# An attention and mixture-of-experts kernel: the second chunk's preprocessing, the gates and the expert weights are placed elsewhere

## The diff under test

- The sync engine loads W1, W2 and the bias in 17 pieces (16 of 128 x 512 f32, and the bias), each behind the shift of one of the tiles 5 to 21, rather than as three loads between the shifts of chunks 0 and 1.
- The first tile's queries and second tile's front come ahead of parts of the second chunk's preprocessing on TensorE, VectorE and ScalarE. The second chunk's transposes, and ScalarE's copy of them, come after step (0, 0). TensorE waits for that copy in `front_qk` of tile 4 and in the first `t_gate`.
- The gates are cut in five parts, behind the steps of tiles 0 to 4; the memsets and copies that the routing needs go with the last part. The two gate sizes are done one after the other and share one buffer.
- GpSimd's four powers for the two chunks are no longer in one loop: the last comes after `silu(0, 0)`.

```diff
--- before.py
+++ after.py
@@ -404,12 +404,19 @@
 
             for b in range(B):
                 shift(0, b)
-            sp.dma_start(b2_bc[:, :], b2.rearrange("e d -> (e d)").partition_broadcast(P)).then_inc(s["wb"], 16)
-            sp.dma_start(w1T[:, :], W1T).then_inc(s["ww"], 16)
-            sp.dma_start(w2T[:, :], W2T).then_inc(s["ww"], 16)
+            def expert_weights(i):
+
+                at = slice(i % E * HID, (i % E + 1) * HID)
+                if i < 2 * E:
+                    sp.dma_start((w1T, w2T)[i // E][:, at], (W1T, W2T)[i // E][:, at]).then_inc(s["ww"], 16)
+                else:
+                    sp.dma_start(b2_bc[:, :], b2.rearrange("e d -> (e d)").partition_broadcast(P)).then_inc(s["wb"], 16)
+
             for c in range(1, NC):
                 for b in range(B):
                     shift(c, b)
+                    if 1 <= c * B + b - B <= 2 * E + 1:
+                        expert_weights(c * B + b - B - 1)
 
             def fetch(t):
                 r = sp.value_load(meta_i[0:1, 0, t:t + 1], min_val=0, max_val=XROWS - P)
@@ -577,17 +584,17 @@
 
             first_z(0)
             exponential(0)
+            queries(0, 0)
             values(0, 0)
-            for c in range(1, AHEAD):
-                first_z(c)
+            exponential(1)
             for b in range(B):
                 take_rest(b)
-            queries(0, 0)
-            exponential(1)
             keys(0)
             for c in range(NC):
                 for b in range(B):
                     step(c, b)
+                    if c == 0 and b == 0:
+                        first_z(1)
             outputs_T(NT - 1)
             take_h(NC - 2)
             normalise(NT - 1)
@@ -654,10 +661,13 @@
             pool.memset(kp[0:1, :, :], 0.0).then_inc(s["half_ok"], 1)
             pool.memset(euler[:, :], math.e).then_inc(s["half_ok"], 1)
             pool.wait_ge(s["half_ok"], 4)
-            for c in range(AHEAD):
-                for v_ready, r_ready in (("a_ve", "a_rs"), ("a_ve2", "a_rs2")):
-                    pool.wait_ge(s[v_ready], c + 1)
-                    pool.tensor_tensor(rstd[:, c, :], ve[:, c, :], half[:, :], ALU.pow).then_inc(s[r_ready], 1)
+            def first_power(c, v_ready, r_ready):
+                pool.wait_ge(s[v_ready], c + 1)
+                pool.tensor_tensor(rstd[:, c, :], ve[:, c, :], half[:, :], ALU.pow).then_inc(s[r_ready], 1)
+
+            first_power(0, "a_ve", "a_rs")
+            first_power(0, "a_ve2", "a_rs2")
+            first_power(1, "a_ve", "a_rs")
 
             def keys(n):
                 until(pool, s["rk"], n + 1)
@@ -769,6 +779,7 @@
 
             keys(0)
             silu(0, 0)
+            first_power(1, "a_ve2", "a_rs2")
             keys(1)
             for c in range(NC):
                 for b in range(B):
@@ -890,7 +901,6 @@
 
             dve.wait_ge(s["x_in1"], 16)
             layernorm_sums(1, lambda b: x_all[:, 4 + b, :], "a_st", "a_mv", "a_ve")
-            first_norm(1, sq)
 
             def front1(n, b):
                 until(dve, s["pqk"], n + 1)
@@ -1002,34 +1012,52 @@
                 if b == (2 if last else 3) and routed(c):
                     settle(c - BEHIND)
 
-            def gates():
...
+            def gate_sizes(i, tmp, size, done):
+
+                m = mod[:, :, i * D:(i + 1) * D]
+                dve.tensor_scalar(tmp[:, :, :], m, 0.0, 2.0, ALU.is_ge, ALU.mult).then_inc(s["mg"], 1)
+                dve.scalar_tensor_tensor(size[:, :, :], m, -1.0, m, ALU.mult, ALU.max).then_inc(s["mg"], 1)
+                dve.wait_ge(s["mg"], done + 2)
+                dve.tensor_scalar_max(size[:, :, :], size[:, :, :], 0.25).then_inc(s["mg"], 1)
+                dve.wait_ge(s["mg"], done + 3)
+                dve.scalar_tensor_tensor(m, tmp[:, :, :], -1.0, size[:, :, :], ALU.add, ALU.mult).then_inc(s["mg"], 1)
+                dve.wait_ge(s["mg"], done + 4)
+
+            def gates(n):
+
+                if n == 0:
+                    dve.wait_ge(s["w_wo"], 16)
+                    dve.tensor_scalar_mul(wo_sb[:, :, :], wo_sb[:, :, :], 0.5).then_inc(s["mg"], 1)
+                    dve.wait_ge(s["mcb"], B)
+                    gate_sizes(2, ya, sq, 1)
+                if n == 1:
+                    dve.wait_ge(s["w_out"], 16)
+                    for i, dst in enumerate((grow, move)):
+                        for lo in (0, 2):
+                            dve.tensor_tensor(dst[:, lo:lo + 2, 1, :], mod[:, 2 - lo:4 - lo, 2 * D:3 * D],
+                                              ow_bc[:, i, :].unsqueeze(1).to_broadcast([P, 2, D]), ALU.mult).then_inc(s["mg"], 1)
+                    dve.wait_ge(s["mg"], 9)
+                if n == 2:
+                    m = mod[:, :, 4 * D:5 * D]
+                    dve.tensor_scalar_add(m, m, 1.0).then_inc(s["mg"], 1)
+                    dve.wait_ge(s["mg"], 10)
+                    for i, dst in enumerate((grow, move)):
+                        dve.tensor_copy(dst[:, 3:4, 0, :], mod[:, 0:1, (4 - i) * D:(5 - i) * D]).then_inc(s["mg"], 1)
+                        dve.tensor_copy(dst[:, 0:3, 0, :], mod[:, 1:4, (4 - i) * D:(5 - i) * D]).then_inc(s["mg"], 1)
+                    dve.tensor_scalar_mul(dlam[:, :], ident, cst[:, C_LAM:C_LAM + 1]).then_inc(s["dl"], 1)
+                    dve.wait_ge(s["mg"], 14)
+                if n == 3:
+                    gate_sizes(5, yb, sq, 14)
+                if n == 4:
+                    dve.memset(count[:, :], 0.0).then_inc(s["init"], 1)
+                    dve.tensor_copy(ids[:, :, :].rearrange("p b c -> p (b c)"), cst[:, C_ROW:C_ROW + 2 * B]).then_inc(s["init"], 1)
+                    dve.tensor_copy(tri[:, :], cst[:, C_TRI:C_TRI + P]).then_inc(s["init"], 1)
+                    dve.tensor_copy(one[:, :], cst[:, C_ONE:C_ONE + P]).then_inc(s["init"], 1)
+                    dve.memset(pad[:, 0:D + 1], 0.0).then_inc(s["init"], 1)
+                    dve.tensor_copy(pad[:, D + 1:].bitcast(I32), cst[:, C_PAD:C_PAD + 1]).then_inc(s["init"], 1)
+                    dve.memset(pad_i[:, :], E * REGION).then_inc(s["init"], 1)
+                    dve.memset(base[:, SEG:], float(E * REGION)).then_inc(s["init"], 1)
+                    dve.wait_ge(s["init"], 10)
 
             def statistics(n):
                 made = {"x": "n_x", "y": "yc", "z": "n_af"}
@@ -1115,40 +1143,29 @@
 
             dve.wait_ge(s["g1"], 2)
             front1(0, 0)
+            first_norm(1, sq)
+            front2(0, 0)
+            front1(1, 1)
+            queries(0, 0)
             modulate_chunk(1, sq)
-            front2(0, 0)
             own = cst[:, C_BM:C_BM + 2 * HV].rearrange("p (h w) -> p h w", w=VW)[:, :, DH]
             dve.wait_ge(s["sigR"], 4)
             dve.tensor_tensor(epsk[:, :], own[:, 0:HD], deps[:, 0:HD], ALU.mult).then_inc(s["eps"], 1)
             for n in range(B):
                 dve.tensor_tensor(state[:, old_state(n), HD:, DH], own[:, HD:], deps[:, HD:], ALU.mult).then_inc(s["eps"], 1)
+            front3(0, 0)
+            front2(1, 1)
+            second_norm(1, sq)
             for i, dst in enumerate((grow, move)):
                 dve.tensor_copy(dst[:, :, 2, :], mod[:, :, (1 - i) * D:(2 - i) * D]).then_inc(s["init"], 1)
-            second_norm(1, sq)
-            dve.memset(count[:, :], 0.0).then_inc(s["init"], 1)
-            dve.tensor_copy(ids[:, :, :].rearrange("p b c -> p (b c)"), cst[:, C_ROW:C_ROW + 2 * B]).then_inc(s["init"], 1)
-            dve.tensor_copy(tri[:, :], cst[:, C_TRI:C_TRI + P]).then_inc(s["init"], 1)
-            dve.tensor_copy(one[:, :], cst[:, C_ONE:C_ONE + P]).then_inc(s["init"], 1)
-            queries(0, 0)
-            front1(1, 1)
-            front3(0, 0)
-            front2(1, 1)
             dve.wait_ge(s["x_in2"], 16 * (NC - AHEAD))
             dve.wait_ge(s["w_mask"], 16)
-            dve.wait_ge(s["init"], 6)
+            dve.wait_ge(s["init"], 2)
             for c in range(NC):
                 for b in range(B):
                     step(c, b)
-                    if c == 0 and b == 0:
-                        dve.wait_ge(s["mcb"], B)
-                        dve.wait_ge(s["a_zT"], AHEAD)
-                        gates()
-                        dve.tensor_scalar_mul(dlam[:, :], ident, cst[:, C_LAM:C_LAM + 1]).then_inc(s["dl"], 1)
-                        dve.memset(pad[:, 0:D + 1], 0.0).then_inc(s["init"], 1)
-                        dve.tensor_copy(pad[:, D + 1:].bitcast(I32), cst[:, C_PAD:C_PAD + 1]).then_inc(s["init"], 1)
-                        dve.memset(pad_i[:, :], E * REGION).then_inc(s["init"], 1)
-                        dve.memset(base[:, SEG:], float(E * REGION)).then_inc(s["init"], 1)
-                        dve.wait_ge(s["mg"], 18)
+                    if c == 0 or b == 0 and c == 1:
+                        gates(c * B + b)
 
             tau = cst[0:1, C_TAU:C_TAU + FT]
 
@@ -1303,7 +1320,7 @@
             statistics(NT)
             dve.wait_ge(s["meta"], 1)
             dve.wait_ge(s["wb"], 16)
```

(14 more changed lines are left out.)

## The computation

```python
mod = (_silu(L0_c) @ L0_wmod).reshape(L0_c.shape[0], 6, 1, -1)
sa, ca, ga, sb, cb, gb = (mod[:, i] for i in range(6))
ga = (2 * (ga >= 0) - 1) * jnp.maximum(jnp.abs(ga), 0.25)
gb = (2 * (gb >= 0) - 1) * jnp.maximum(jnp.abs(gb), 0.25)
h = _layernorm(x) * (1 + ca) + sa
x = x + ga * attn(h)
h = _layernorm(x) * (1 + cb) + sb
x = x + gb * ffn(h)
# attn: v, p = split(_ln(x) @ W_in); q, k = softmax over each head's 16 of _ln(x) @ Wq + bq, @ Wk + bk
#       k = (1 - smear) * k + smear * (k of the token before)
#       attn = tril(q k^T * decay mask), normalised by its row sums; out = _ln(silu(p) * (attn v) @ W_out)
# ffn:  top 2 of 8 experts by x @ Wg^T; each expert gelu(x W1 + b1) W2 + b2, summed with softmax weights
```

## The kernel as it stood

| | |
|---|---|
| time, median of 3 (us) | 552.99 (549.95 to 552.99) |
| profiled execution, its own time (us) | 553.12 |
| its span (us) | 551.3 |
| PE busy (us, share) | 462.4 (84%) |
| PEld busy | 350.8 (64%) |
| DVE busy | 396.8 (72%) |
| ACT busy | 300.2 (54%) |
| POOL busy | 350.7 (64%) |

### One profiled run, no edit

One profiled execution on the slowest core, in us unless ns is written; L12 is line 12 of the kernel. 1 busy time (PEld: TensorE's weight loads), 2 busy tenths in 40 slices (PEclk: granted clock), 3 DMA queues, 4 the chain that ended last, 5 costly groups with the idle time before them and its releaser, 6 DMA issues.

```text
span 551.3 us, 14833 instructions
## 1 busy us (share of the span) xinstructions
PE 462.4 (84%) x4187; PEld 350.8 (64%) x4187; DVE 396.8 (72%) x1345; ACT 300.2 (54%) x872; POOL 350.7 (64%) x493
## 2 busy tenths in 40 slices
PE   5367794999999999999989998766899989998780
PEld 3134452666666666666666655555899879998780
DVE  7848754888897887887787787585757765555567
ACT  1143352777776756767657656424655545555440
POOL 1223362777778988988988888775745674444440
PEclk9579796999999999999999999776999999999985
DMA  9200071000001001010010110012222342223726
GB/s 305 64 10 20 10 291 74 11 21 11 21 13 30 25 22 34 26 36 25 21 35 26 30 31 26 29 36 69 65 72 62 90 105 66 70 75 91 236 68 188
DMA packets 33646, 35.03 MB, mean 64 GB/s; under 512 B 6189, under 2 KB 29200, under 8 KB 33184
## 3 DMA queue, kind: packets, MB, share of 16 engines
q1 hardware_dynamic: 26080, 20.39, 12.8%
q0 software_dynamic: 4320, 8.47, 4.6%
q10 hardware_dynamic: 3168, 5.23, 3.0%
HBM read 18.72 MB, written 11.61 MB: 55 GB/s over the span
## 4 chain that ended last, share of the span: by engine, by line
PE 47%; POOL 14%; DVE 14%; DMA 12%; issue 9%; ACT 2%; SPq 1%; DVEq 1%; POOLq 0%; ACTq 0%
PE SS L1599 7%; POOL expert_in L725 5%; PE O L1457 4%; DMA expert_out<-kp,state 4%; PE O L1610 4%; PE M L1610 3%; DMA state<-expert_in 3%; PE SX L1435 3%; PE PV L1414 3%; DMA kp<-k 3%; PE M L1509 3%; PE M L1511 2%; PE SX L1410 2%; POOL gg L745 2%; PE TA L1481 2%
## 5 line engine op out<-in xcount | busy, mean ns | idle before, releaser
L616 ACT ACTIVATE Pm<-SS,smallt 128x128 f32<-128x128 f32 x284 | 81.1, 368 | 75.7 <-PE SS L1599 75.5
L789 POOL DMA_INDIRECT expert_out<-kp,state x71 | 71.6, 1008 | 66.3 <-DVE kp L1277 57.2
L1599 PE MATMUL SS<-zT_all 128*128 128x128 f32 x568 | 77.0, 280 | 0.0
L1599 PEld LDWEIGHTS SS<-zT_all 128*128 128x128 f32 x568 | 70.9, 196 | 0.0
L943 DVE TENSOR_TENSOR Pm<-SX,cst 128x1024 f32<-128x1024 f32 x32 | 39.1, 1222 | 20.7 <-PE SS L1435 20.4
L667 POOL TENSOR_TENSOR k<-ex,rk 128x256 f32<-128x256 f32 x32 | 20.5, 642 | 50.2 <-DVE rk L910 39.4
L1457 PE MATMUL O<-Pm,vs 128*17 128x128 f32 x1024 | 49.2, 285 | 0.0
L525 ACT ACTIVATE nt<-x_all,nshift,nrs 128x128 f32<-128x128 f32 x56 | 27.3, 488 | 30.8 <-POOL nshift L687 30.7
L1457 PEld LDWEIGHTS O<-Pm,vs 128*17 128x17 f32 x1024 | 19.7, 97 | 35.3 <-issue 33.4
L725 POOL DMA_INDIRECT expert_in<-work,desti x32 | 33.3, 1041 | 10.5 <-issue 6.7
L1277 DVE TENSOR_SCALAR kp<-kp,state 128x128 f32<-128x128 f32 x71 | 22.1, 311 | 24.5 <-DVE kp L1270 23.1
(11 more groups left out here) (260 smaller groups left out, 1285.7 us busy)
## 6 DMA issues: line engine op xcount, KB each, us to landing
state<-expert_in SPq DMA_DIRECT2D x71, 65.0 KB, 1.8
kp<-k SPq DMA_DIRECT2D x32, 112.0 KB
x_all<-in_x_dram SPq DMA_DIRECT2D x8, 256.0 KB, 6.5
w1T<-in_W1T_dram SPq DMA_DIRECT2D x1, 2048.0 KB, 9.1
w2T<-in_W2T_dram SPq DMA_DIRECT2D x1, 2048.0 KB, 14.8
y_all<-expert_out ACTq DMA_DIRECT2D x4, 512.0 KB, 4.0
out_dram<-x_all SPq DMA_DIRECT2D x6, 256.0 KB, 2.4
expert_out<-kp,state POOLq DMA_INDIRECT x71, 2.3
```

The lines of the kernel that those rows point to most:

```text
L616: act.activation(hT[:, u % 2, k, :], S[u % 2][:, k * P:(k + 1) * P], ACT.Gelu, bias=smallt[:, bass.ds(e * 4 + k + SM_B1, 1)]).then_inc(s[" ...
L789: pool.indirect_dma_start(Y, bass.IndirectOffsetOnAxis(ap=xt[:, u, D + 1:D + 2].bitcast(I32), axis=0), ys[:, u, :], None, bounds_check=2 * ...
L1599: ins = pe.matmul(S[u % 2][:, k * P:(k + 1) * P], w1s[:, u % 4, k * P:(k + 1) * P], xT[:, u % 4, :], start=True, stop=True)
```

## Timing with the edit

Change in run time: -4.1%.

| | before | after |
|---|---|---|
| time, median (us) | 551.76 (549.95 to 552.99) | 529.12 (526.96 to 533.11) |
| profiled execution, its own time (us) | 553.12 | 533.11 |
| its span (us) | 551.3 | 531.3 |
| PE, DVE, POOL busy (us) | 462.4, 396.8, 350.7 | 456.7, 399.7, 351.7 |

The changed kernel takes 0.9591 of the time before (95% interval 0.9532 to 0.9651), 22.6 us less by the medians. Its engines are busy as long as before within 1.3%: what went away is waiting. Times are those of fast executions; one execution of the kernel with two loads of 2 MB (535.19 us), over 1.5% above that kernel's fastest, is left out of its median.

The account below looks back on a forecast made before the run. Where the change acts, the prediction held the kernel bound by waits, not TensorE's work, in three stretches. Its terms, 8 + 4 + 10.2 + 2 = 24 us off 553, gave 529 us, range 521 to 539.

Parts of the forecast that it names:

- the start: Before the first mask: second chunk's VectorE work and modulation matmuls hide behind the first tile's queries; mask near 36, 8 us less.
- the gates: VectorE's run from 48.77 to 56.85, 8.1 us without a mask, spread over five steps: 4 us less.
- the expert weights' wait: One shift of the keys took 12.22 us behind 4 MB in the queue, an earlier one 2.01: 10.2 us less.
- the clock behind it: Ten microseconds after the slow shift ran at a granted clock of 0.75; without the stall, 2 us more saved.
- I count on half of it being hidden: VectorE's 8.1 us run, spread over five steps, meets an engine busy 8.09 us in 10; half hidden, 4 us less.
- The claim that nothing changes from 100 us on: From 100 us TensorE is busy 10.00 us in 10, so the end moves with the start.

## Review

### Why the prediction was right

The prediction was 529 us by four terms: 8 us at the start, 4 for the gates, 10.2 for the expert weights' wait and 2 for the clock behind it, 24 in all. The time came to 529.12 us, from 551.76. The main cause is that three stalls ahead of the fifth tile's mask are gone, the longest a wait of one small transfer behind 4 MB: at tile 8, 105 us into the kernel, the changed kernel is 25.0 us ahead, and nothing is gained in the steps after it. Of the 25.0 us, 7.8 are there at the first tile's mask, 6.8 come in the next three steps, where the gates stood, 10.0 in the step of the weights' wait, and 0.4 behind it.

**The expert weights, predicted at 12.2 us with the clock: right in kind, 1 to 3 us too large.** In the kernel before, a shift of the keys waited 12.22 us behind 4 MB in the sync engine's queue. With the three loads put back into the changed kernel, the wait was 12.26 us again and the kernel 10.15 us slower at tile 8 (537.44 us in all). With the pieces alone in the kernel before, it was 9.7 us faster there (540.46 us in all), and 11.26 us in the step of the wait. This is the largest of the three. The wait was predicted at 10.2 us, the 12.22 less the 2.01 of an earlier shift. TensorE still had work for the first part of it and stood idle for 9.10 us. That is the 1 us by which the sum was too large in this step. The low clock behind the wait was predicted at 2 us, and the same four pieces of TensorE's work took 4.39 us instead of 2.25, 2.1 more: that was right. In the changed kernel the term is smaller again, because a part of the gates lies in the same step and is hidden while the wait is there. No run issued the loads on another queue, so the order in the queue and the DMA engines being full (a DMA share of 1.00 from 60 to 70 us with the loads put back) are not told apart as the reason for the wait.

The Trainium skill, in its page "DMA: Bandwidth & Descriptors", section "Queues, rings and completion order", says that on each DMA engine descriptors are consumed in ring order. The trace agrees: a shift that otherwise takes 1.7 to 2.0 us took 12.22 and 12.26 us when the loads were issued ahead of it on the same queue.

**The gates, predicted at 4 us: the right mechanism, and the term that was mis-sized.** The gates are VectorE's preparation of the factors for the second half of each tile's work; in the kernel before they are one run of 8.1 us behind the first step, in the changed one five parts. The step of the argument that failed was "I count on half of it being hidden". With the five parts in one run again, the kernel was 7.45 us slower at tile 8 than in the first of two profiles of the changed kernel, and 6.6 than in the second. About 1 us of that is because this run lasted 9.1 us and not 8.1, as some memsets and copies had moved into it. From the kernel before to the changed one, the steps of tiles 1 to 3 gain 6.8 us and the fourth part of the gates costs 1.3 in the step behind them (9.76 against 8.46 us), so some 5.5 us. Spread out, the steps of tiles 1 to 5 take 9.47, 8.72, 9.00, 9.76 and 8.41 us against 8.70 without gates, 1.9 us in sum, so less than a quarter of the 8.1 us is still paid. And the run had a second price that the sum did not hold: TensorE stood idle and came back at the lower clock, a granted 0.69 from 50 to 60 us, where the same projection took 1.71 us instead of 0.86; the step behind the run was 1.6 us longer. The prediction charged a clock term to the weights and none to the gates; there was one behind both. A caution: the whole times give the gates less, 532.35 us against 529.12 and 528.01, and two profiles of one and the same kernel differ by 6.7 us in span, so the size rests on the step starts.

The Trainium skill, in its page "TensorE: Matmul & The Clock Gate", section "HAM oscillation — how this bites in real kernels", describes that a wait for data lets TensorE's clock drop, so that the next block of work starts slowly. The traces agree: with the loads put back the granted clock was 0.50 from 70 to 80 us, around the end of the weights' wait; with the gates in one run it was 0.69 from 50 to 60 us, behind that run; in the changed kernel it was 1.00 from 40 to 90 us.

**The start, predicted at 8 us: right in size, and the path was longer than told.** The prediction put the first queries' lateness down to VectorE's work on the second chunk, and the first mask at 44.34; that is the second half of the first tile's mask, the first half started at 41.97. They moved to 36.15 and 34.21. With the old order put back the first mask was 7.6 us later and tile 8 8.7 us later (536.64 us in all). The 1.1 us more are in the first step, in a stretch with a granted clock of 0.90; that the clock caused them is not shown. VectorE's work on the second chunk ended at 30.08 in the kernel before, 6.7 us ahead of the queries. The chain of waits there:

```profile
27.99 2.09 DVE work L844 x4
...
30.12 1.11 PE TA L1379 x4
31.23 1.71 PE O L1563 x2
...
36.46 0.28 ACT qT L505
...
36.77 0.22 DVE qw L936
```

TensorE stood idle for 7.93 us until VectorE's normalisation of the second chunk was done, then did its transposes and the modulation matmuls, and only then the first queries: it was TensorE's order of work, behind VectorE's, that held them. The change moved both. The queries themselves moved by 11 us, 36.77 to 25.75, and 3.1 us of this went into the second chunk's modulation and statistics, which now stand between the queries and the first addition of the shifted keys.

**The claim that nothing changes from 100 us on: right, but for chance.** Steps from tile 7 to 28 are the same within about half a microsecond in both kernels. The profile of the changed kernel lost 5.9 us in one late step, where one addition took 3.12 us instead of 0.42; taken again, the kernel did not show it and the profiled execution took 526.47 us.

Undone one at a time, the three parts cost 10.15, 7.45 and 8.7 us, 26.3 in all, against 25.0 us together. One overlap is visible: the fourth part of the gates lies in the step where the weights stalled. That step took 9.76 us without the stall and 19.39 with it, 9.6 us more; in the kernel before, where no gates lie in it, it fell from 19.72 to 8.46, 11.3 us. The total of the prediction was so near because two errors went against each other, the gates 1.5 to 3.5 us too small and the weights 1 to 3 us too large. That 529 and 529.12 agree to a tenth of a microsecond is chance: the four times of the changed kernel lie between 526.96 and 533.11, and the prediction started from 553 us where the median of the kernel before came to 551.76.

### What to carry to other kernels

A large load that nobody needs for hundreds of microseconds can still stall the kernel, if small transfers of every step go out behind it on the same queue: put it behind them in pieces that land before the next one is issued. Of two loads of 2 MB the first cost its step 2.2 to 3.3 us and the second 0.5; with 256 KB pieces most steps are as long as without, and single steps about 1 us longer, in two of the profiles, are not shown to be their doing. Preparatory work in one run on an engine that is busy 85% of each step could here be paid down over a few steps for a quarter of its length, and the gain was more than that: TensorE, which had waited for the run, also came back at a lower clock. To size such terms, compare the starts of the same instruction in every step, as whole times of one kernel scattered by 6 us here.

### What the runs showed of the hardware that was not expected

- One VectorE addition of 128x256 f32 took 3.12 us once, against a median of 0.416, in the same kernel that did not show it when run again. No cause was found.
- The granted clock was 0.51 from 310 to 315 us, after it; TensorE had stood idle for 3.1 us just before.
- A 2 MB load behind one shift held the next shift back by 2.0 us (step 2.2 to 3.3 us longer), and an equal one four steps later only made its step 0.45 us longer. The waits ended 9.4 and 9.7 us after the issue of the loads; VectorE needed the shift 7.5 and 9.3 us after it.
- A shift of the keys now and then takes about 1 us longer than the others: VectorE waited 0.85 us in the kernel before with the pieces alone and 1.22 us with the gates in one run, both before any piece of the weights was issued, and 1.11 us in the second profile of the changed kernel. No cause was found.
